# Normalising x ahead of the edges, four packs put by in DRAM, and one-hots that interleave 4 columns

**Profile.** How to read it: one execution, slowest core, us unless ns; L and a number is a source line. 1 busy time by engine, 2 the same in 40 slices (tenths; PEclk the granted TensorE clock), 3 DMA queues, 4 the chain that set the end, 5 groups by cost and what they waited for, 6 DMA issues and landing times.

```text
span 1840.9 us, 24581 instructions
## 1 busy us (share of the span) xinstructions
PE 1361.0 (74%) x6776; PEld 1110.5 (60%) x6776; DVE 919.4 (50%) x2840; ACT 721.8 (39%) x1912; POOL 1081.3 (59%) x1112
## 2 busy tenths in 40 slices
PE   1499999957766369999625899962889953898592
PEld 0385555546555258888514788852778842887481
DVE  6535767665555245555414555542555543454232
ACT  2870000054553146666214556622554622452120
POOL 2200577547574677777677777747777757731412
PEclk9995555577877679999756999976899976999796
DMA  9149533234453258886336778725788725774673
GB/s 314 63 127 319 153 91 90 69 100 128 149 168 85 95 180 244 252 256 201 108 120 185 248 243 257 235 86 156 206 259 255 228 91 164 230 225 148 190 245 95
DMA packets 206737, 324.84 MB, mean 176 GB/s; under 512 B 37084, under 2 KB 137251, under 8 KB 206219
## 3 DMA queue, kind: packets, MB, share of 16 engines
q1 hardware_dynamic: 146443, 173.67, 28.9%
q0 software_dynamic: 52608, 142.00, 27.8%
q10 hardware_dynamic: 7552, 7.60, 1.3%
HBM read 254.29 MB, written 75.25 MB: 179 GB/s over the span
## 4 chain that ended last, share of the span: by engine, by line
PE 44%; POOL 16%; ACT 11%; DVE 11%; issue 10%; DMA 6%; SPq 1%; DVEq 0%; ACTq 0%; POOLq 0%
PE ps L690 12%; PE ps L713 10%; POOL ring L409 10%; PE ps L775 8%; PE ps L762 8%; ACT keep L871 6%; POOL slot_inputs L426 5%; DMA ring<-h_rows,recs 3%; PE ps L674 2%; DVE S L1150 1%; DMA big<-in_L_ffn_W_dram 1%; POOL work L440 1%; PE ps L742 1%; DMA work<-x_rows 1%; ACT L896 1%
## 5 line engine op out<-in xcount | busy, mean ns | idle before, releaser
L409 POOL DMA_INDIRECT ring<-h_rows,recs x837 | 812.0, 970 | 272.4 <-issue 246.5
L713 PE MATMUL ps<-ring,S 128*128 128x256 f32 x1674 | 445.5, 425 | 141.9 <-DVE S L1150 141.9
L871 ACT ACTIVATE keep<-lockb,coef 128x128 f32<-128x128 f32 x882 | 350.1, 481 | 435.3 <-DVE coef L1143 435.3
L713 PEld LDWEIGHTS ps<-ring,S 128*128 128x128 f32 x1674 | 354.3, 216 | 211.1 <-DVE S L1150 153.4
L1150 DVE SCALAR_TENSOR_TENSOR S<-iota_row,coef,keep 128x128 f32<-128x128 f32 x882 | 290.4, 351 | 83.8 <-ACT keep L871 55.1
L762 PE MATMUL ps<-work,big 128*128 128x128 f32 x2128 | 276.5, 286 | 5.5 <-DMA big<-in_L_ffn_W_dram 5.4
L762 PEld LDWEIGHTS ps<-work,big 128*128 128x128 f32 x2128 | 265.3, 203 | 7.4 <-DMA big<-in_L_ffn_W_dram 6.7
L775 PE MATMUL ps<-big,work 128*128 x1064 | 258.8, 387 | 9.4 <-ACT work L896 7.7
L690 PE MATMUL ps<-work 128*128 128x147 bf16 x832 | 226.9, 453 | 0.0
L775 PEld LDWEIGHTS ps<-big,work 128*128 128x128 f32 x1064 | 195.9, 194 | 35.5 <-issue 13.6
L896 ACT ACTIVATE work<-ps,param_cols 128x128 f32<-128x128 f32 x532 | 150.4, 368 | 134.4 <-PE ps L762 133.1
(11 more groups left out here) (209 smaller groups left out, 1102.5 us busy)
## 6 DMA issues: line engine op xcount, KB each, us to landing
big<-in_L_ffn_W_dram SPq DMA_DIRECT2D x133, 512.0 KB, 5.4
big<-slot_inputs SPq DMA_DIRECT2D x133, 128.0 KB, 4.0
slot_outputs<-work SPq DMA_DIRECT2D x133, 128.0 KB
ring<-h_rows,recs POOLq DMA_INDIRECT x837, 3.3
slot_inputs<-zeros SPq DMA_DIRECT2D x2, 3968.0 KB, 21.6
h_rows<-ring SPq DMA_DIRECT2D x7, 899.5 KB, 5.0
xw<-x_rows SPq DMA_DIRECT2D x49, 128.0 KB
x_rows<-xw SPq DMA_DIRECT2D x49, 128.0 KB, 3.6
```

What stands on the lines that cost most here:

```text
L409: g.indirect_dma_start(places[q][:, u, :], None, h_dram, bass.IndirectOffsetOnAxis(ap=idx[:, c, 0:1], axis=0)).then_inc(gathered[q], 16)
L713: pe.matmul(ps[:, w % 2, 0:D], S[:, t % NS, :], places[place_of[i]][:, u, 0:D], start=(c == 0), stop=(c == COLS - 1)).then_inc(messages_up, 1)
L871: act.activation(keep[:, i % 2, u, :], lockb[:, w % NLOCKB, :], ACT.Identity, scale=coef[:, i % 2, 5, u:u + 1], bias=coef[:, i % 2, 4, u:u ...
```

**Starting point.**

| what | value |
|---|---|
| time, median of 3 runs | 1843.29 us (1841.91 to 1847.72) |
| profiled execution, its own time | 1842.6 us |
| span of the profiled execution | 1840.9 us |
| busy: TensorE matmul / weight load | 1361.0 / 1110.5 us |
| busy: VectorE / ScalarE / GpSimd | 919.4 / 721.8 / 1081.3 us |
| granted clock, 27 to 95 us and 95 to 140 us | 1.00 |
| granted clock, 140 to 260 us and 260 to 368 us | 0.52 and 0.50 |

**Task.**

```python
x = x + gnn(layernorm(x), edges, edge_weight, node_lock, W, b)
x = x + moe(layernorm(x), gamma, beta, Wr, br, W1, b1, W2, b2)   # 8 experts, top 2

# gnn
h = x @ prune(W).T                       # threshold from the column norms of x
msg = edge_weight[:, None] * h[src]
norm_msg = norm(msg, axis=1)
mask = (norm_msg < 0.1 * sum(norm_msg) / E) & ~(locked[dst] | (src == dst))
out = segment_sum(where(mask, 0, msg), dst) + b
```

**Modification.** x is loaded and normalised first, with the rows of a quad shared by VectorE and GpSimd, and statistics are one quad ahead; edges follow. GpSimd gathers packs 20 to 23 first, into four places of the ring; they are stored to DRAM, the places are used for earlier packs, and each of the four is loaded back in its turn. The first 24 packs use 12 places instead of the first 12. Scatters come later behind their group, and the groups have other sizes. The one-hots of the histogram keep 4 columns beside each other instead of 16, so the elements that a matmul reads lie 8 bytes apart instead of 32. Some steps of VectorE's loop change places.

```diff
+FINE = 4
+EARLY = 24
+SPILL = (20, 21, 22, 23)
-GROUPS = (12, 12, 10, 9, 6)
-SCATTER_LAG = 4
-FFN_LAG = 6
+GROUPS = (12, 11, 10, 9, 7)
+SCATTER_LAGS = (8, 5, 5, 5, 4)
+FFN_LAG = 2
...
-            q = i if i < PERM + EXTRA else (i - PERM - EXTRA) % PERM
+            q = i % RINGED if i < EARLY else (i - EARLY) % PERM
...
-        oneB = work[:, o:o + BATCH * P].bitcast(BF16).rearrange("p (s b t) -> p s b t", s=2, t=BATCH)
+        oneB = work[:, o:o + BATCH * P].bitcast(BF16).rearrange("p (s f b t) -> p s f b t", s=2, t=FINE, f=BATCH // FINE)
...
             # gpsimd
+                for q in range(QUADS):
+                    for w in quad_windows(q):
+                        if w % 2 == 1:
+                            pool.wait_ge(scale1, q + 1)
+                            if q >= 2:
+                                pool.wait_ge(turned1, q - 1)
+                            g.tensor_scalar(xn[:, q % 2, w % QUAD, :], xin[:, w, :], mv[:, w, 0:1], rstd[:, w:w + 1],
+                                            ALU.subtract, ALU.mult).then_inc(xn_pool, 1)
+
                 pool.wait_ge(edges_in, 9 * 16)
...
+                def gather_ahead(n):
+
+                    if n % 2 == 0:
+                        pool.wait_ge(spill_rec, 16 * (len(SPILL) // 2))
+                    gather_rows(RINGED - len(SPILL) + n, recs_spill[:, n // 2, :, :], n % 2)
...
-                gather_over(0)
+                pool.wait_ge(over_ready, 1)
+                pool.wait_ge(lock_up, 1)
+                for n in range(len(SPILL)):
+                    gather_ahead(n)
                 for i in range(SLOTS):
-                    if i < PACKS:
+                    if i < PACKS and i not in SPILL:
                         gather_pack(i)
-                    if i == PERM + EXTRA - 1:
+                    if i == 1:
+                        gather_over(0, True)
+                    if i == RINGED - 1:
...
             # sync
                 sp.wait_ge(cleared, 1)
+                for q in range(0, QUADS, 2):
+                    load_quad(sp, q)
...
+                for n in range(len(SPILL)):
+                    q = RINGED - len(SPILL) + n
+                    sp.wait_ge(gathered[q], 16 * UN)
+                    sp.dma_start(spill_dram[n * P:(n + 1) * P, :], places[q].rearrange("p u d -> p (u d)")
+                                 ).then_inc(spilled, 16)
...
+                def load_spilled(i):
+                    n = SPILL.index(i)
+                    sp.wait_ge(spilled, 16 * len(SPILL))
+                    sp.wait_ge(messages_up, UN * (before_in[i] + 1))
+                    sp.dma_start(places[place_of[i]].rearrange("p u d -> p (u d)"), spill_dram[n * P:(n + 1) * P, :]
+                                 ).then_inc(reloaded[n], 16)
...
             # tensor
-                        last = pe.matmul(ps[:, 7, 0:3 * WINDOWS], oneB[:, n % 2, :, t],
-                                         partA[:, n % 2, :, :, t].rearrange("p m a -> p (m a)"), start=False,
+                        last = pe.matmul(ps[:, 7, 0:3 * WINDOWS], oneB[:, n % 2, t // FINE, :, t % FINE],
+                                         partA[:, n % 2, t // FINE, :, :, t % FINE].rearrange("p m a -> p (m a)"), start=False,
...
             # vector
+                measure_quad(0)
                 for q in range(QUADS):
-                    norm_quad(q)
+                    if q + 1 < QUADS:
+                        measure_quad(q + 1)
+                    scale_quad(q)
+
+                dve.wait_ge(edges_in, 9 * 16)
...
-                    dve.tensor_tensor(oneB[:, s], iota_t[:, :, :], across(bcol[:, at], P), ALU.is_equal)
+                    dve.tensor_tensor(oneB[:, s], iota_t[:, :, :].unsqueeze(1).to_broadcast([P, F, P, FINE]),
+                                      fine(bcol[:, at]).unsqueeze(2).to_broadcast([P, F, P, FINE]), ALU.is_equal)
                     dve.wait_ge(A_eq, n + 1)
-                    dve.tensor_tensor(partA[:, s], oneA[:, s].unsqueeze(1).to_broadcast([P, 3, WINDOWS, BATCH]),
-                                      w_parts[:, :, at].unsqueeze(2).to_broadcast([P, 3, WINDOWS, BATCH]), ALU.mult
-                                      ).then_inc(one_hots, 1)
+                    for m in range(3):
+                        last = dve.tensor_tensor(partA[:, s, :, m], oneA[:, s],
+                                                 fine(w_parts[:, m, at]).unsqueeze(2).to_broadcast([P, F, WINDOWS, FINE]),
+                                                 ALU.mult)
+                    last.then_inc(one_hots, 1)
...
-                    if i % 2 == 1 and i < PACKS:
-                        sum_window(i // 2)
...
+                    if i % 2 == 1 and i < PACKS:
+                        sum_window(i // 2)
                     for w in combine_in.get(i, ()):
                         combine(w)
+                    if i % 2 == 1 and i < PACKS:
+                        scale_window(i // 2)
```

More of the change, by code:

```diff
@@ L69, in gnn_moe_kernel @@
     NOWHERE = int(BIG)
+    SCRATCH_QUADS = 6
     assert ROW % BATCH == 0 and FULL == P - 1 and NLOCK % LROW == 0 and LPART <= P and WINDOWS % HGROUP == 0
-    assert sum(GROUPS) == WINDOWS
+    assert sum(GROUPS) == WINDOWS and EARLY <= 2 * GROUPS[0]
+    RINGED = PERM + EXTRA
     ends = [sum(GROUPS[:g + 1]) for g in range(len(GROUPS))]
@@ L104, in gnn_moe_kernel @@
         combine_in.setdefault(combine_at[w], []).append(w)
-    scatter_in = {last_pack[g] + SCATTER_LAG: g for g in range(len(GROUPS))}
+    scatter_in = {last_pack[g] + SCATTER_LAGS[g]: g for g in range(len(GROUPS))}
+    spill_dram = nc.dram_tensor("put_by", (len(SPILL) * P, PSIZE), F32).ap()
     h_dram = nc.dram_tensor("h_rows", (WINDOWS * P, HROW), F32).ap()
@@ L163, in gnn_moe_kernel @@
         places += [big[:, q * PSIZE:(q + 1) * PSIZE].rearrange("p (u d) -> p u d", u=UN) for q in range(EXTRA)]
-        place_of, turn_of, before_in = [], [], []
+        place_of, landed, before_in = [], [], []
+        count_of = [0] * RINGED
+        for n in range(len(SPILL)):
+            count_of[RINGED - len(SPILL) + n] += 16 * UN
         for i in range(PACKS):
-            q = i if i < PERM + EXTRA else (i - PERM - EXTRA) % PERM
+            q = i % RINGED if i < EARLY else (i - EARLY) % PERM
             earlier = [j for j in range(i) if place_of[j] == q]
             place_of.append(q)
-            turn_of.append(len(earlier) + 1)
+            count_of[q] += 0 if i in SPILL else 16 * UN
+            landed.append(count_of[q])
             before_in.append(earlier[-1] if earlier else None)
@@ L218, in gnn_moe_kernel @@
         junk = xw[:, :, :].rearrange("p s d -> p (s d)").rearrange("p (s n) -> p s n", s=2)
-        below = big[:, KC * WINDOWS * P - BOUNDS * SAMPLES:].rearrange("p (w s) -> p w s", w=BOUNDS)
-        o = WINDOWS * D
+        wrow = ring[:, WINDOWS * D:WINDOWS * D + KC * D].rearrange("p (c d) -> p c d", c=KC)
+        o = 0
         absw = ring[:, o:o + ROW]
@@ L226, in gnn_moe_kernel @@
         o += ROW
-        wrow = ring[:, o:o + KC * D].rearrange("p (c d) -> p c d", c=KC)
+        below = ring[:, o:o + BOUNDS * SAMPLES].rearrange("p (w s) -> p w s", w=BOUNDS)
+        o += BOUNDS * SAMPLES
+        lockB = ring[:, o:o + LROW * P // 2].bitcast(BF16).rearrange("p (b t) -> p b t", t=LROW)
+        o += LROW * P // 2
+        lockA = ring[:, o:o + LROW * WINDOWS // 2].bitcast(BF16).rearrange("p (a t) -> p a t", t=LROW)
+        o += LROW * WINDOWS // 2
+        assert o <= SCRATCH_QUADS * QUAD * D
         bounds = sb("bounds", [P, BOUNDS])
@@ L355, in rows_of, with arrival @@
             return P if w < WINDOWS - 1 else TAIL
+        def arrival(q):
+            first, last = (q, q) if q < 2 else (q // 2 * 2, min(q // 2 * 2 + 1, QUADS - 1))
+            return x_in[q if q < 2 else 1 + q // 2], 16 * (last - first + 1)
         def load_quad(engine, q):
@@ L389, in _, with gather_rows @@
                 g.tensor_copy(rec[:, :, 2], raw[:, 2, :]).then_inc(rec_parts, 1)
[L391 to L398, removed]
+                def gather_rows(q, records, half):
+                    idx = records.bitcast(I32)
+                    for u in range(UN):
+                        g.indirect_dma_start(places[q][:, u, :], None, h_dram,
+                                             bass.IndirectOffsetOnAxis(ap=idx[:, half * UN + u, 0:1], axis=0)
+                                             ).then_inc(gathered[q], 16)
+                def gather_ahead(n):
+                    if n % 2 == 0:
+                        pool.wait_ge(spill_rec, 16 * (len(SPILL) // 2))
+                    gather_rows(RINGED - len(SPILL) + n, recs_spill[:, n // 2, :, :], n % 2)
                 def gather_pack(i):
@@ L405, in gather_pack, with gather_over @@
                         pool.wait_ge(messages_up, UN * (before_in[i] + 1))
[L406 to L413, removed]
+                    elif q >= RINGED - len(SPILL):
+                        pool.wait_ge(spilled, 16 * len(SPILL))
```

(137 more changed lines are left out.)

114 lines of the change are left out of this document (39 added, 75 removed).

**Predicted.** The prediction took the threshold to bound the start of summing, then GpSimd's gathers, then the last group's tail. 1843 - 135 (up to the last message) + 18 (longer tail) = 1726 us; it predicted 1725 us, between 1680 and 1785.

**After the run.** New time over old: 0.9234, so faster.

The changed kernel takes 1703.3 us (median of 4 runs, 1700.96 to 1705.21) against 1842.6 us; the ratio is 0.9234, with a 95% interval of 0.9212 to 0.9255. The span of the profiled execution is 1700.3 us against 1840.9 us, 140.6 us less.

A forecast was written before the change was run, and what follows sets the result against it.

The forecast's parts named there:

- GpSimd set the end once messages can be summed: From the first message on, GpSimd's gathers are the pace: busy 152 us with 159 instructions from 660 to 860 us.
- the first message near 305 us: Start of summing: messages start near 305 instead of 379 us, with histogram batches of 3.5 us, 52 batches 180 us.
- the front: Start of the kernel: x no longer waits for the edges; about 30 us off the start of h and histogram.
- the histogram bound by strided reading: Histogram on TensorE: 0.27 us a matmul comes from the 32-byte stride; with 8 bytes VectorE becomes the limit.
- the first gather near 125 us: GpSimd's first gather no longer waits for the extra record and starts near 125 us, 70 us earlier.
- sixteen packs instead of twelve: GpSimd's gathers before the first message: sixteen packs can land instead of twelve, so it doesn't stop for a full ring.
- longer lags of the scatters: GpSimd's waits for routing: longer scatter lags take some 10 us off each.
- 135 us up to the last message: Gain up to the last message: most of 70 to 90 us, plus some 10 us off each routing wait.
- the longer tail: Behind the last message: seven windows instead of six in the last group, two more tiles; 18 us back.
- The strongest way to the other side: VectorE's one-hots: runs of four lose two elements per cycle, histogram 295 us, time about 1855 us; slower: chance 0.05.

**Why the prediction was right.**

The change makes the kernel 139 us faster, 1703.3 us instead of 1842.6, because GpSimd's row of gathers, which paces the kernel, starts 84 us earlier (114.7 us instead of 198.6) and stands still 84 us less on its way. By the profile, 42 us of that standstill were waits for the threshold and for places of the ring behind the first twelve packs (25.0, 4.8 - 0.3 and 13.2 - 0.3 us), and 41.6 us waits for routing in front of the first four scatters. Together that is 168 us; the last message ends 160.7 us earlier (1500.8 instead of 1661.5), so 7 us of the sum aren't found there. The tail behind it gives 20 us back. 1725 us was forecast, between 1680 and 1785.

- The forecast had GpSimd set the end once messages can be summed. That is right, and shown by runs. With the one-hots put back to runs of 16 the first message came 70.5 us later, but the kernel took only 39.8 us more, and GpSimd's added waits make 40.5 us. With GpSimd's row begun 54 us later, and room left for it by VectorE, the kernel took 44.6 us more; some 11 of the 54 us came back, since fewer gathers lay beside the one-hots.
- It had the first message near 305 us: it came at 279. Mostly one size was off. A batch of one-hots takes 3.04 us and not 3.5: its five instructions are recorded with 4 x 0.56 + 1.22 = 3.46 us, but each begins some 0.1 us before the one ahead of it has ended. So the histogram takes 157 us and not 180. h starts 34 us earlier and the histogram 31, where 30 were forecast; what in the front brings that wasn't run alone.
- It had the histogram bound by strided reading and not by the clock, from eight matmuls on the locked nodes that had the same stride of 32 bytes and ran at full clock. This is now shown: at the same granted clock, 0.51 against 0.52 and 0.50, a matmul takes 0.146 us where its elements lie 8 bytes apart and 0.273 where they lie 32 bytes apart, and with the stride alone put back it takes 0.273 us again. The Trainium skill (SBUF — State Buffer, section "Door 1: The DMA port swizzle", the note on "cachelines") says that SBUF has lines of 16 bytes and that reading wants two hits in a line; this trace agrees: 8 bytes apart is two to a line, and the eight matmuls on the locked nodes, 16 bytes apart after the change and 32 before, took 2.05 and 2.09 us, both at full clock.
- It had the first gather near 125 us, 70 us earlier: it came at 114.7, 84 us earlier.
- It had sixteen packs instead of twelve keep GpSimd from stopping for a full ring: this step wasn't what did it, though the sum didn't suffer. Without the four packs put by, the kernel took 1708.4 us, 5 us more and within the uncertainty, and GpSimd waited 3.0 and 5.0 us. With the first message at 279 us twelve places nearly suffice; it is the earlier threshold that empties the ring in time.
- It had longer lags of the scatters take some 10 us off each wait for routing: 41.6 us for four. Only the sum is right: the second wait grew from 6.8 to 17.3 us, and the others shrank by 22, 16 and 14. With all scatters 4 packs behind their group again the kernel took 52.3 us more, with 53.9 us more standstill.
- The forecast of 135 us up to the last message was 26 us short. With 40 us for the waits for routing it had some 95 for the earlier start and the ring together, and these gave 84 + 42 = 126.
- It had the longer tail cost 18 us: from the last message to the end it is 199.5 us against 179.4, so 20. The larger last group wasn't run alone.
- The strongest way to the other side, that runs of four elements slow VectorE, was wrong as a mechanism: they cost VectorE nothing (1220 ns against 1218 for 2048 elements). What the prediction didn't see is what the gain of the histogram hangs on. Since TensorE no longer holds VectorE up, VectorE's one-hots follow each other without a gap, and an instruction of GpSimd that arrives among them can be kept out to the end of the histogram. With the runs of four alone in the kernel before, the time rose by 20 us, to 1864.9 us: the instruction ahead of the first gather took 97.8 us. With the first gather of the changed kernel put off to 170 us (the extra record's gather first again, and the zeros written ahead of it) the kernel took 1824.0 us, outside the range of the forecast; with one gap of 4 us for it in VectorE's work 1747.9. The changed kernel escaped this: its first gather came 3 us after the gapless row had begun, at 111.5 us, and got in; why isn't shown. That the forecast was spared this is luck.

The main cause is thus the start of the gathers together with the standstill that is taken off them. The faster histogram is worth 40 us here, and less than nothing alone.

**What to carry to other kernels.**

Find the engine whose row of work has no slack, and price every part of a change by when that row starts and where it stands still: here 70 us of an earlier threshold were worth 40, and 54 us of standstill in front of scatters 52. Before making VectorE's stage denser, look what GpSimd must start while it runs, and leave a gap of a few us for it: 4 us were worth 76 here. When one-hots or other matrices are interleaved, keep the elements that a matmul reads close enough together; 8 bytes apart was 1.9 times as fast as 32.

**What was not expected of the hardware.**

A row of VectorE instructions, each 0.56 to 1.22 us long, with two inputs in SBUF and no idle time between them, kept a GpSimd instruction out for 95.7 us in one run (a gather) and 97.8 us in another (an addition on one column). Yet GpSimd's gathers go on beside such a row when they are already running, at 1.5 us from one to the next against 1.25 us without it, and VectorE's batches still come every 3.04 us. A gap of 4.0 us was enough to get them started. The Trainium skill (SBUF — State Buffer, section "SBUF: two separate sides") calls the ports that both engines share "an exclusive lock, not a bandwidth split" that the first to start holds "for the whole instruction"; these runs agree that the loser is blocked fully, but it was blocked over some 30 batches of five instructions and not over one. That it is these ports that keep GpSimd out isn't shown by a run. Why the first gather of the changed kernel got in at 114.7 us, among the instructions of the same gapless row, and the one at 169.9 us did not, stays open.
